# Eight layers of attention and experts in one kernel: the experts' first products are placed among the last steps of the attention ahead of them

## The chip, the cores and the metric

The kernel runs on the eight cores of one Trainium2 chip. Each core has five engines that run side by side, each through its own queue in order: TensorE (PE in the profile; PEld is its loading of weights), VectorE (DVE), ScalarE (ACT), GpSimd (POOL) and SyncE (SP), which here only issues transfers. They wait for one another by semaphores. The time is that of the slowest core, in microseconds on the device. The cores share nothing in this kernel: each has eight sequences of its own and all the weights.

## What is computed

The state x has 64 sequences of 128 tokens with 128 features, eight sequences to a core; a context of 77 tokens with 128 features belongs to each. Four pairs of a cross-attention and a feed-forward layer follow, each added to x. The change touches the end of the first two attentions and the start of the expert layers behind them:

```python
x = x + _L0_xattn_ref(_layernorm(x, axis=-1), ctx_1024, ...)   # 16 heads of 8
x = x + _L0_ffn_ref(_layernorm(x, axis=-1), ...)               # 8 experts, 2 chosen
x = x + _L1_xattn_ref(_layernorm(x, axis=-1), ctx_1024, ctx_1024, mask, ...)  # 16 heads of 64
x = x + _L1_ffn_ref(_layernorm(x, axis=-1), ...)               # 8 experts, 2 chosen, gated
...
# L0 experts
g = gelu(xt @ wg1 + bg1); probs = softmax(g @ wg2); gates = top 2 of probs
y = sum over e of gates[e] * (gelu(xt @ w_in[e]) @ w_out[e])
# L1 experts
probs = softmax(xt @ gate_w); gates = top 2, divided by their sum
y = sum over e of gates[e] * ((silu(xt @ gate_e) * (xt @ up_e)) @ down_e)
```

All experts are computed for every token; the gates of those not chosen are zero. Everything is in 32-bit floating point.

## The kernel before

There are eight phases: 0, 2, 4 and 6 are attentions, 1, 3, 5 and 7 the layers behind them. A batch b is one sequence of 128 tokens, NB = 8 of them. Each phase is a function that gives, for each engine, what it issues in a head (`tensor_head`, `scalar_head`, ...) and in a step (`tensor_step`, ...). `order_of_steps` lays them in a row for all engines alike: the steps of phase p, and head j of phase p+1 ahead of one of its last steps, so that the last head falls just ahead of the last step. No planner is there: what stands in a head or a step is the order on the engine. A TensorE instruction that waits holds all that is behind it.

In phases 0 and 2 (`attention`) a batch has G = 2 steps, so steps 0 to 15 compute scores. Step i computes the scores of its heads, turns (transposes) the normalised probabilities of step i−2 (L297), which ScalarE copies from PSUM in two halves (L444, L450), and multiplies them with the values (`value_product`, L320 in phase 0, L328 in phase 2); ScalarE copies that result (L460). Steps 16 and 17 only finish the last two steps, and step 18 the output of the last batch: a turn in phase 0 (L234), a product of eight matmuls in phase 2 (L237), which VectorE adds to x (L525 to L532, L530 and L532). The last exponential of the softmax is issued in step 15 (L477).

In phases 1 and 3 (`experts`) the heads do for batch 0 the transpose of the normalised x (`turn_x`, L1089), in phase 1 the gate's hidden product (L1094) with a Gelu on ScalarE (L1156), and the router's product (L1099, L1101); head 5 is the first product up. A product up (L1114) is four matmuls of 128 by 128 for two experts in phase 1, one in phase 3, into one of three PSUM banks, 0 to 2, by `n % UPS`. ScalarE applies Gelu (L1173) or Silu (L1177); in phase 3 VectorE multiplies the halves (L1213). A product down (L1126) follows two steps behind, and VectorE adds it to x times its gate (L1226). Banks 0 and 1 hold the attention's scores, 2 and 3 its turned probabilities, 6 and 7 its projections; `take` waits until the phase ahead has freed a bank.

The choice of experts is `Router`: `shift` (maximum of the logits and difference, VectorE, L999 and L1001), `exponential` (GpSimd, L1005), then 7 or 9 linked small VectorE instructions (L1015 to L1039) that end in the gates. The layer norm of a batch is `norm_begin` (two statistics, VectorE, L56 and L58), `norm_rstd` (GpSimd, L64 and L66) and `norm_end` (application, VectorE, L72). The two places of change are called the first handover (phase 0 to 1, about 69 to 90 us) and the second (phase 2 to 3, about 257 to 282 us).

```python
    def tensor_step(pe, n):
        b, u = divmod(n, UB)
        if n + LEAD < UB * NB:
            product_up(pe, *divmod(n + LEAD, UB), n + LEAD)
        if b + 1 < NB and u < 3:
            (turn_x, gate_hidden, route)[u](pe, b + 1)
        if n >= LAG:
            product_down(pe, (n - LAG) % UB, n - LAG)
```

## Time and profile before

| what | value |
|---|---|
| time, median of 3 runs | 784.83 us (784.33 to 786.28) |
| time of the profiled execution | 784.53 us |
| its slowest span, core 5 | 783.0 us |
| spans of the eight cores | 776.8 to 783.0 us |
| mean granted clock | 0.966 (core 5) to 0.973 (cores 1, 3) |
| TensorE busy on core 5 | 711.4 us, 91% |
| VectorE, ScalarE, GpSimd busy on core 5 | 483.5, 385.6, 132.7 us |

The span runs from the first to the last instruction of a core. A granted clock of 1 is 2.4 GHz for TensorE, 0.5 is 1.2 GHz. In a timeline a line can stand for several instructions (x8); a 32-bit product has two records for each matmul, a transpose has one, and the duration of a group of matmuls holds the drain of the last one. "Idle before" is the time the engine stood still ahead of the line and what released it.

### The profile page before, as it was taken

The page shows a single profiled execution, that of the slowest core. Times are in us where ns is not written, and L with a number is a line of the kernel's source. Part 1 is how long each engine was busy: PE and PEld are TensorE (multiplying, and loading weights), DVE is VectorE, ACT ScalarE, POOL GpSimd, SP SyncE. Part 2 cuts the span into 40 slices and gives each one's busy share as a digit, 9 for nine tenths or more (in the row PEclk, how much of TensorE's full clock was granted, in tenths as well). Part 3 has the DMA queues.
Part 4 walks back from the last instruction along what each step waited for, and adds up shares of the span by engine and source line. Part 5 has one row for each costly group of instructions (what it writes and reads, how often), then busy time and mean ns, then how long its engine had stood idle before and what let it go on. Part 6 is the DMA issues. An engine that isn't in the chain of part 4 may idle for free.

```text
span 783.0 us, 18448 instructions; the slowest of 8 cores (776.8 to 783.0 us)
## 1 busy us (share of the span) xinstructions
PE 711.4 (91%) x5797; PEld 601.0 (77%) x5797; DVE 483.5 (62%) x1381; ACT 385.6 (49%) x984; POOL 132.7 (17%) x218
## 2 busy tenths in 40 slices
PE   6998999989999799999999998798999999999854
PEld 5676999877788699999888887576777777677632
DVE  2898477698888667665334334573545656755673
ACT  2676333265565432223433433344877767666620
POOL 2210232200000121220001002651002111201110
PEclk9999799999999999999999999799999999999995
DMA  6930000000000020000000000000000000000000
GB/s 200 332 132 3 1 1 2 2 1 2 1 1 2 2 108 2 2 3 2 1 2 1 2 1 2 1 1 1 1 2 2 1 2 8 1 2 8 1 8 7
DMA packets 4373, 16.72 MB, mean 21 GB/s; under 512 B 684, under 2 KB 3309, under 8 KB 3514
## 3 DMA queue, kind: packets, MB, share of 16 engines
q1 hardware_dynamic: 4138, 15.48, 5.9%
q8 instruction: 51, 0.84, 0.4%
q14 instruction: 40, 0.33, 0.1%
q10 hardware_dynamic: 144, 0.08, 0.0%
HBM read 15.03 MB, written 0.52 MB: 20 GB/s over the span
## 4 chain that ended last, share of the span: by engine, by line
PE 67%; DVE 12%; issue 12%; ACT 5%; POOL 3%; DVEq 1%; DMA 0%; POOLq 0%; ACTq 0%
PE banks L1114 8%; PE banks L297 5%; PE banks L1126 4%; PE banks L791 4%; PE banks L237 4%; PE banks L834 3%; PE banks L219 3%; PE banks L226 3%; PE banks L223 2%; PE banks L275 2%; PE banks L320 2%; POOL r_ex L1005 2%; PE banks L811 2%; PE banks L784 2%; PE banks L1348 2%
## 5 line engine op out<-in xcount | busy, mean ns | idle before, releaser
L1114 PE MATMUL banks<-part_xn_t,w 128*128 128x128 f32 x768 | 104.2, 280 | 0.3 <-DVE part_h L1213 0.3
L1114 PEld LDWEIGHTS banks<-part_xn_t,w 128*128 128x128 f32 x768 | 95.8, 196 | 1.2 <-issue 1.2
L64 POOL TENSOR_SCALAR rstd<-moments 128x1 f32<-128x1 f32 x64 | 12.2, 190 | 457.3 <-DVE moments L58 457.0
L1126 PE MATMUL banks<-w,part_h 128*128 128x128 f32 x512 | 74.7, 279 | 0.0
L297 PE MATMUL banks<-constants,part_probs 128*77 128x128 f32 (+1 forms) x512 | 72.9, 278 | 0.2 <-issue 0.2
L297 PEld LDWEIGHTS banks<-constants,part_probs 128*77 128x77 f32 (+1 forms) x512 | 60.4, 148 | 9.4 <-issue 7.6
L1126 PEld LDWEIGHTS banks<-w,part_h 128*128 128x128 f32 x512 | 64.8, 192 | 0.9 <-issue 0.2
L1005 POOL TENSOR_TENSOR r_ex<-constants,r_shifted 128x8 f32<-128x8 f32 (+1 forms) x24 | 50.9, 2119 | 82.1 <-DVE r_shifted L1001 82.1
L642 DVE TENSOR_REDUCE part_peak<-banks 128x4 f32<-128x820 f32 (+1 forms) x48 | 44.8, 933 | 26.2 <-PE banks L275 21.3
L1226 DVE SCALAR_TENSOR_TENSOR x_all<-banks,part_gates,x_all 128x128 f32<-128x128 f32 x128 | 44.4, 347 | 22.0 <-PE banks L1126 16.9
L473 ACT ACTIVATE part_probs<-banks,part_minus_peak 128x205 f32<-128x205 f32 x128 | 53.4, 433 | 2.4 <-DVE part_minus_peak L651 2.4
L1177 ACT ACTIVATE part_silu<-banks 128x256 f32<-128x256 f32 x64 | 24.5, 383 | 52.2 <-PE banks L1114 45.7
L444 ACT ACTIVATE part_probs_t<-banks 77x512 f32<-77x512 f32 x64 | 37.9, 592 | 21.5 <-PE banks L297 21.3
L552 DVE TENSOR_TENSOR part_probs<-part_probs,part_recip 128x820 f32<-128x820 f32 (+1 forms) x48 | 45.1, 939 | 3.4
L450 ACT ACTIVATE part_probs_t<-banks 77x512 f32<-77x512 f32 (+1 forms) x64 | 38.0, 593 | 6.3 <-PE banks L297 6.3
L66 POOL TENSOR_TENSOR rstd<-rstd,constants 128x1 f32<-128x1 f32 x64 | 36.3, 567 | 10.1 <-POOL rstd L64 0.9
L834 PEld LDWEIGHTS banks<-v,part_probs_t 78*128 78x128 f32 x256 | 32.2, 192 | 7.4 <-issue 7.4
L834 PE MATMUL banks<-v,part_probs_t 78*128 78x65 f32 x256 | 32.2, 269 | 0.0
L549 DVE RECIPROCAL part_recip<-part_total 128x8 f32<-128x8 f32 (+1 forms) x64 | 12.0, 188 | 32.4 <-ACT part_probs L473 30.2
L324 PE MATMUL banks<-part_probs_t,part_v 77*64 77x128 f32 x256 | 28.8, 293 | 2.6 <-ACT part_probs_t L450 2.5
L275 PE MATMUL banks<-part_k_t,part_q_t 64*128 64x205 f32 x256 | 31.1, 360 | 0.0
L1213 DVE TENSOR_TENSOR part_h<-banks,part_silu 128x256 f32<-128x256 f32 x64 | 27.0, 421 | 6.1 <-ACT part_silu L1177 5.2
(242 smaller groups left out, 1562.4 us busy)
## 6 DMA issues: line engine op xcount, KB each, us to landing
w<-in_w SPq DMA_DIRECT2D x1, 3076.0 KB, 24.1
w<-in_w SPq DMA_DIRECT2D x1, 2064.0 KB, 12.9
w<-in_w SPq DMA_DIRECT2D x1, 2060.0 KB, 15.4
w<-in_w SPq DMA_DIRECT2D x1, 2049.5 KB, 28.3
w<-in_w SPq DMA_DIRECT2D x1, 2049.0 KB, 9.4
w<-in_w SPq DMA_DIRECT2D x1, 1160.0 KB, 30.2
x_all<-in_x SPq DMA_DIRECT2D x4, 128.0 KB, 7.0
out_x<-x_all SPq DMA_DIRECT2D x4, 128.0 KB, 1.7
```

The source lines that it names most:

```text
L275: last = nc.tensor.matmul(score[:, r, c * NK:(c + 1) * NK], q_t[par][rows, ch * S:(ch + 1) * S], k_t[par][rows, ch * NK:(ch + 1) * NK], st ...
L297: last = nc.tensor.transpose(pt[part][0:height, j * 128:(j + 1) * 128], p[:, r, keys], k.ident)
L444: nc.scalar.activation(probs_t[0:C, 0, :], pt[0][0:C, :], ACT.Copy).then_inc(t0_free, 1)
L450: nc.scalar.activation(probs_t[0:height, 1, :], pt[1][0:height, :], ACT.Copy).then_inc(t1_free, 1)
L473: last = nc.scalar.activation(p[:, r, c * NK:(c + 1) * NK], score[:, r, c * NK:(c + 1) * NK], ACT.Exp, bias=minus_peak[:, h:h + 1], scale= ...
L552: nc.vector.tensor_tensor(p, p, recip[0][:, :].rearrange("p (r s) -> p r s", r=2).unsqueeze(3).to_broadcast([S, 2, SL, NK]), ALU.mult).the ...
L642: nc.vector.tensor_reduce(peak[:, :].rearrange("p (r s) -> p r s", r=2), heads_of(raw, NK), AX, ALU.max).then_inc(peak_done, 1)
L834: last = nc.tensor.matmul(pv[:, r, c * VD:(c + 1) * VD], probs_t[gg][:, r, c * S:(c + 1) * S], v[vp][:, gg * HG + 2 * c + r, :], start=Tru ...
L1005: self.nc.gpsimd.tensor_tensor(self.ex, self.k.euler[:, 0:1].to_broadcast([128, self.e]), self.shifted, ALU.pow).then_inc(self.r.ex_ready, 1)
L1114: last = nc.tensor.matmul(up[n % UPS][:, j * 128:(j + 1) * 128], w_in[:, col:col + 128], xn_t[b % 2][:, :], start=True, stop=True)
L1126: last = nc.tensor.matmul(down[m % 2][:, i * 128:(i + 1) * 128], h[m % 4][:, (2 * i + c) * 128:(2 * i + c + 1) * 128], w_out[:, (u * PER + ...
L1226: nc.vector.scalar_tensor_tensor(out=row, in0=down[m % 2][:, i * 128:(i + 1) * 128], scalar=gates[bb % 2][:, e:e + 1], in1=row, op0=ALU.mu ...
```

## The change

`attention` of phases 0 and 2 calls a `fill` of the phase behind it in steps 16, 17 and 18, on TensorE, ScalarE and VectorE. What the fill does comes out of heads and first steps of the experts:

- TensorE (`first_ups`): up product 0 in step 16 (in phase 0 ahead of the value product, in phase 2 at the start of the step), up products 1 and 2 in step 17 behind the turned probabilities and ahead of the value product, and in step 18, ahead of the last output, the transpose of batch 1 and up product 3. They were in the last head and in the experts' steps 0, 1 and 2. Since banks 0 and 1 still hold scores in step 16, up product 0 goes to bank 7, and the others keep three banks in turn (`slot`).
- ScalarE (`first_hidden`): in step 16 the Gelu of the gate (phase 1) or an activation of one column with Silu (phase 3, which brings the table load with it) behind both copies; the first Gelu or Silu of the hidden layer in step 17 behind the copies, the second in step 18.
- VectorE (`first_product`): the statistics of batch 2's norm in step 16; the shift of the router in step 17 in phase 1, step 16 in phase 3; in phase 3 also, in step 17, the first hidden product, all gates of batch 0 and the second hidden product. The application of batch 2's norm goes to the experts' step 0.
- GpSimd does the norm of batch 2 ahead of the first exponential.

```diff
...
 def attention(k, z, phase, me, prev, sb, sem):
-    nc = k.nc
+    nc, following = k.nc, k.layers[(phase + 1) % PHASES]
     layer = {0: 0, 2: 1, 6: 3}[phase]
...
             project(0, i, before(-1, i))
     guest = k.guest if layer == 3 else None
+    fill = following.fill if layer != 3 else None
+    last_steps = (G * NB, G * NB + 1)
     def tensor_step(pe, i):
         b, g = divmod(i, G)
         if i == G * NB + 2:
+            if fill:
+                fill["tensor"](pe, 2)
             project(NB - 1, 0, before(NB + 1, 0))
...
             return
         if layer == 1:
+            if i == last_steps[0]:
+                fill["tensor"](pe, 0)
             in_slot(b, g, 0, project)
...
         if i >= 2:
             turn_probs(pe, g, i, 1)
+        if fill and i in last_steps[layer:]:
+            fill["tensor"](pe, i - G * NB)
         in_slot(b, g, 1, project)
...
             for gap in range(1, 3 if guest else 0):
                 guest.scalar(act, i, gap)
+            if fill:
+                fill["scalar"](act, 2)
             return
...
             act.wait_ge(t1_full, i - 1)
             nc.scalar.activation(probs_t[0:height, 1, :], pt[1][0:height, :], ACT.Copy).then_inc(t1_free, 1)
+        if fill and i in last_steps:
+            fill["scalar"](act, i - G * NB)
         in_slot(b, g, 1, evacuate_act)
...
             for gap in range(3, 6 if guest else 0):
                 guest.vector(dve, i, gap)
+            if fill:
+                fill["vector"](dve, i - G * NB)
             return
...
     UB = E // PER
     LEAD, LAG, UPS = 1, 2, 3
+    slot = lambda n: 7 if n == 0 else (n - 1) % UPS
     GATES_AT = (3, 4, 5, 5) if layer == 0 else (4, 5, 6, 7)
...
     h = [sb(f"h{i}", [128, 256 * PER]) for i in range(4)]
     gate_h = sb("gate_h", [128, 128])
+    silu_first = sb("silu_first", [128, 1])
     gates = [sb(f"gates{i}", [128, E]) for i in range(2)]
     router = Router(k, E, 2, layer == 1, ((0, 0), (NB, 7 * NB))[layer])
-    up = [k.psum[:, i, :] for i in range(UPS)]
+    up = lambda n: k.psum[:, slot(n), :]
     down = [k.psum[:, 3 + i, :] for i in range(2)]
...
         if u == 0:
             pe.wait_ge(xt_ready, b + 1)
-        if n < UPS:
-            take(pe, n)
+        if n <= UPS:
+            take(pe, slot(n))
         else:
...
         for j in range(4):
             col = u * 512 + j * 128
-            last = nc.tensor.matmul(up[n % UPS][:, j * 128:(j + 1) * 128], w_in[:, col:col + 128], xn_t[b % 2][:, :], start=True, stop=True)
+            last = nc.tensor.matmul(up(n)[:, j * 128:(j + 1) * 128], w_in[:, col:col + 128], xn_t[b % 2][:, :], start=True, stop=True)
         last.then_inc(up_full, 1)
...
         if j >= 2 and j < 5:
             (turn_x, gate_hidden, route)[j - 2](pe, 0)
-        if j >= 5:
-            product_up(pe, 0, j - 5, j - 5)
     def tensor_step(pe, n):
         b, u = divmod(n, UB)
-        if n + LEAD < UB * NB:
+        if UPS < n + LEAD < UB * NB:
             product_up(pe, *divmod(n + LEAD, UB), n + LEAD)
-        if b + 1 < NB and u < 3:
+        if b + 1 < NB and u < 3 and n > 0:
             (turn_x, gate_hidden, route)[u](pe, b + 1)
         if n >= LAG:
             product_down(pe, (n - LAG) % UB, n - LAG)
+    def first_ups(pe, part):
+        if part == 2:
+            turn_x(pe, 1)
+        for u in ((0,), (1, 2), (3,))[part]:
+            product_up(pe, 0, u, u)
     def x_out(act, b):
...
         if j == 0:
             act.wait_ge(k.loaded[phase], k.loads[phase])
-        if j in (2, 3):
-            (x_out, gate_act)[j - 2](act, 0)
+        if j == 2:
+            x_out(act, 0)
+    def first_hidden(act, part):
+        if part == 0 and layer == 1:
+            nc.scalar.activation(silu_first[:, :], k.ident[:, 0:1], ACT.Silu)
+        if part == 0:
+            gate_act(act, 0)
+        else:
+            hidden_out(act, part - 1)
     def scalar_step(act, n):
...
         if b == NB:
             return
+        if n > 1:
+            hidden_out(act, n)
+        if b + 1 < NB and u < 2:
+            (x_out, gate_act)[u](act, b + 1)
+    def hidden_out(act, n):
         act.wait_ge(up_full, n + 1)
...
             if n >= 4:
                 act.wait_ge(down_full, n - 3)
-            nc.scalar.activation(h[n % 4][:, :], up[n % UPS], ACT.Gelu).then_inc(h_ready, 1)
+            nc.scalar.activation(h[n % 4][:, :], up(n), ACT.Gelu).then_inc(h_ready, 1)
         else:
             if n >= 2:
                 act.wait_ge(h_ready, n - 1)
-            nc.scalar.activation(silu[n % 2][:, :], up[n % UPS][:, 0:256], ACT.Silu).then_inc(silu_ready, 1)
-        if b + 1 < NB and u < 2:
-            (x_out, gate_act)[u](act, b + 1)
+            nc.scalar.activation(silu[n % 2][:, :], up(n)[:, 0:256], ACT.Silu).then_inc(silu_ready, 1)
     def norm_begin(dve, b):
...
         if j < 4:
             (norm_begin, norm_end)[j % 2](dve, j // 2)
-        if j == 5:
-            router.shift(dve, logits, 0)
     def gate_part(dve, part, b):
...
         else:
             (router.probabilities, router.choice, router.renormal)[part](dve, b)
+    def hidden_product(dve, n):
+        if layer == 1:
+            dve.wait_ge(silu_ready, n + 1)
+            if n >= 4:
+                dve.wait_ge(down_full, n - 3)
+            nc.vector.tensor_tensor(h[n % 4][:, :], up(n)[:, 256:512], silu[n % 2][:, :], ALU.mult).then_inc(h_ready, 1)
+    def first_product(dve, part):
+        if part == 0:
+            norm_begin(dve, 2)
+        if part == 1 - layer:
+            router.shift(dve, logits, 0)
+        if part == 1 and layer == 1:
+            hidden_product(dve, 0)
+            for link in range(4):
+                gate_part(dve, link, 0)
+            hidden_product(dve, 1)
     def vector_step(dve, n):
         b, u = divmod(n, UB)
-        if b < NB and layer == 1:
-            dve.wait_ge(silu_ready, n + 1)
-            if n >= 4:
-
-                dve.wait_ge(down_full, n - 3)
-            nc.vector.tensor_tensor(h[n % 4][:, :], up[n % UPS][:, 256:512], silu[n % 2][:, :], ALU.mult).then_inc(h_ready, 1)
+        if b < NB and n > 1:
+            hidden_product(dve, n)
         if n >= LAG:
...
         if b == NB:
             return
-        if u == 0 and b + 2 < NB:
+        if u == 0 and 0 < b < NB - 2:
             norm_begin(dve, b + 2)
+        if n == 0:
+            norm_end(dve, 2)
         if u == 2 and b + 1 < NB:
...
             if (n - step) % UB == 0 and 0 < of < NB:
                 gate_part(dve, part, of)
-        if b == 0 and u < 2:
+        if b == 0 and u < 2 and layer == 0:
             for part in ((0, 1), (2, 3))[u]:
                 gate_part(dve, part, 0)
-        if u == UB - 2 and b + 2 < NB:
+        if u == UB - 2 and 0 < b < NB - 2:
             norm_end(dve, b + 2)
...
             norm_rstd(k, pool, n0 + j // 2)
         if j == 5:
+            norm_rstd(k, pool, n0 + 2)
             router.exponential(pool, 0)
     def gpsimd_step(pool, n):
         b, u = divmod(n, UB)
-        if u == 0 and b + 2 < NB:
+        if u == 0 and 0 < b < NB - 2:
             norm_rstd(k, pool, n0 + b + 2)
...
     me.head = dict(tensor=tensor_head, scalar=scalar_head, vector=vector_head, gpsimd=gpsimd_head)
     me.step = dict(tensor=tensor_step, scalar=scalar_step, vector=vector_step, gpsimd=gpsimd_step)
-    me.released = {i: [(h_ready, UB * NB)] for i in range(UPS)}
+    me.fill = dict(tensor=first_ups, scalar=first_hidden, vector=first_product)
+    me.released = {i: [(h_ready, UB * NB)] for i in range(UPS)} | {7: [(h_ready, 1)]}
     me.released |= {3: [(x_step, E * NB)], 4: [(x_step, E * NB)], 5: [(xt_ready, NB), router.shift_done(NB - 1)]}
```

TensorE, first handover, from the second half of step 16's turns on. Before (L234 turns an output, L1099 is the router's product, L1094 the gate's):

```order
L297 MATMUL banks<-constants,part_probs 77x128 x4
L320 MATMUL banks<-part_probs_t,part_v 32x128 x8
L1099 MATMUL banks<-w_gate,part_gate_h 128x8
L297 MATMUL banks<-constants,part_probs 77x128 x8
L320 MATMUL banks<-part_probs_t,part_v 32x128 x8
L1114 MATMUL banks<-part_xn_t,w 128x128 x4
L234 MATMUL banks<-constants,part_o_t 128x128
L1114 MATMUL banks<-part_xn_t,w 128x128 x4
L1089 MATMUL banks<-constants,xn 128x128
L1114 MATMUL banks<-part_xn_t,w 128x128 x4
L1094 MATMUL banks<-part_xn_t,wg 128x128
```

Now (L1130 is the up product, L1105 the transpose, L1110 and L1115 gate and router):

```order
L297 MATMUL banks<-constants,part_probs 77x128 x4
L1130 MATMUL banks<-part_xn_t,w 128x128 x4
L320 MATMUL banks<-part_probs_t,part_v 32x128 x8
L1115 MATMUL banks<-w_gate,part_gate_h 128x8
L297 MATMUL banks<-constants,part_probs 77x128 x8
L1130 MATMUL banks<-part_xn_t,w 128x128 x8
L320 MATMUL banks<-part_probs_t,part_v 32x128 x8
L1105 MATMUL banks<-constants,xn 128x128
L1130 MATMUL banks<-part_xn_t,w 128x128 x4
L234 MATMUL banks<-constants,part_o_t 128x128
L1110 MATMUL banks<-part_xn_t,wg 128x128
```

One up product has moved ahead of the value product of step 16, two ahead of that of step 17, one ahead of the turn of the last output, and the three small products of batch 1 follow one another with one up product among them.

ScalarE, first handover, from the last exponential of the softmax on. Before (L1156 is the gate's Gelu, L444 and L450 the copies):

```order
L477 ACTIVATE part_probs<-part_probs 128x616
L1156 ACTIVATE part_gate_h<-banks,w_gate 128x128
L444 ACTIVATE part_probs_t<-banks 77x512
L450 ACTIVATE part_probs_t<-banks 77x512
L460 ACTIVATE part_o_t<-banks 64x128
L444 ACTIVATE part_probs_t<-banks 77x512
L450 ACTIVATE part_probs_t<-banks 77x512
L460 ACTIVATE part_o_t<-banks 64x128
L1173 ACTIVATE part_h<-banks 128x512
L1151 ACTIVATE part_xn_t<-banks 128x128
L1173 ACTIVATE part_h<-banks 128x512
```

Now (L1177 is the gate's Gelu, L454 and L460 the copies, L1209 the hidden layer's Gelu):

```order
L489 ACTIVATE part_probs<-part_probs 128x616
L454 ACTIVATE part_probs_t<-banks 77x512
L460 ACTIVATE part_probs_t<-banks 77x512
L1177 ACTIVATE part_gate_h<-banks,w_gate 128x128
L472 ACTIVATE part_o_t<-banks 64x128
L454 ACTIVATE part_probs_t<-banks 77x512
L460 ACTIVATE part_probs_t<-banks 77x512
L1209 ACTIVATE part_h<-banks 128x512
L472 ACTIVATE part_o_t<-banks 64x128
L1209 ACTIVATE part_h<-banks 128x512
L1172 ACTIVATE part_xn_t<-banks 128x128
```

The gate's Gelu now stands behind the two copies of step 16, and the first hidden Gelu ahead of the output copy of step 17.

VectorE, second handover, right behind the shift of batch 0. Before (L530 and L532 add the output, L1213 is the hidden product):

```order
L530 TENSOR_TENSOR part_y<-banks,part_ybias 128x128
L532 TENSOR_TENSOR x_all<-x_all,part_y 128x128
L1213 TENSOR_TENSOR part_h<-banks,part_silu 128x256
L56 BN_STATS stats<-x_all 128x6
L58 BN_AGGR moments<-stats 128x2
L1015 TENSOR_REDUCE r_total<-r_ex 128x1
L1016 RECIPROCAL r_recip<-r_total 128x1
L1017 TENSOR_SCALAR r_p<-r_ex,r_recip 128x8
L1021 MAX r_top<-r_p 128x8
L1022 MAX_INDEX r_index<-r_top,r_p 128x8
L1213 TENSOR_TENSOR part_h<-banks,part_silu 128x256
L1026 TENSOR_REDUCE r_total<-r_top 128x1
```

Now, right behind the same shift (L1244 is the hidden product):

```order
L1244 TENSOR_TENSOR part_h<-banks,part_silu 128x256
L1029 TENSOR_REDUCE r_total<-r_ex 128x1
L1030 RECIPROCAL r_recip<-r_total 128x1
L1031 TENSOR_SCALAR r_p<-r_ex,r_recip 128x8
L1035 MAX r_top<-r_p 128x8
L1036 MAX_INDEX r_index<-r_top,r_p 128x8
L1040 TENSOR_REDUCE r_total<-r_top 128x1
L1041 RECIPROCAL r_recip<-r_total 128x1
L1045 TENSOR_TENSOR r_hot<-constants,r_index 128x16
L1049 SCALAR_TENSOR_TENSOR r_weighed<-r_hot,r_recip,r_top 128x16
L1053 TENSOR_REDUCE part_gates<-r_weighed 128x8
L1244 TENSOR_TENSOR part_h<-banks,part_silu 128x256
```

The first hidden product and the gates now stand ahead of the addition of the last output, which comes behind the second hidden product.

## Rows read from the trace of the kernel before

**Rows 1.** which core: span in us and mean granted clock, view of all cores

```profile
core 1: 777.2 us, clock 0.973
...
core 5: 783.0 us, clock 0.966
core 6: 782.4 us, clock 0.966
```

**Rows 2.** core 5, TensorE, timeline: start, duration, line, operation, [idle before, releaser]

```profile
69.24 0.33 PE L1089 MATMUL banks<-constants,xn 128*128 128x128 f32 x1
...
77.20 1.07 PE L320 MATMUL banks<-part_probs_t,part_v 77*32 77x128 f32 x16 [2.67 <-ACT part_probs_t L450]
```

**Rows 3.** core 6, TensorE, timeline, first transpose of the experts

```profile
70.55 0.33 PE L1089 MATMUL banks<-constants,xn 128*128 128x128 f32 x1
```

**Rows 4.** core 1, TensorE, timeline of the first handover

```profile
69.02 0.33 PE L1089 MATMUL banks<-constants,xn 128*128 128x128 f32 x1
...
82.28 0.27 PE L234 MATMUL banks<-constants,part_o_t 128*128 128x128 f32 x1
82.39 1.06 PE L1114 MATMUL banks<-part_xn_t,w 128*128 128x128 f32 x8
83.28 0.27 PE L1089 MATMUL banks<-constants,xn 128*128 128x128 f32 x1
...
85.54 1.14 PE L1126 MATMUL banks<-w,part_h 128*128 128x128 f32 x8
...
89.26 0.30 PE L1089 MATMUL banks<-constants,xn 128*128 128x128 f32 x1
```

**Rows 5.** core 5, stretches: start:end length, busy by engine, then PEclk, DMA, GB/s

```profile
78.00:80.00 2.00, 2.00 (x15) 1.80 (x10) 0.39 (x2) 0.52 (x2) 0.57 (x1) 0.59 0.04 8
88.00:90.00 2.00, 2.00 (x18) 2.00 (x17) 1.23 (x6) 1.07 (x3) 0.05 (x1) 0.85 0.01 4
262.00:264.00 2.00, 1.22 (x6) 1.25 (x7) 1.82 (x4) 0.94 (x2) 0.00 (x0) 0.67 0.00 0
```

**Rows 6.** core 1, a stretch of the pause in the first handover, same columns

```profile
76.00:78.00 2.00, 1.02 (x17) 0.85 (x17) 0.07 (x1) 0.73 (x2) 0.00 (x0) 1.00 0.03 8
```

**Rows 7.** core 5, ScalarE, timeline of the first handover

```profile
74.32 1.28 ACT L1156 ACT_TABLE_LOAD   x1
75.62 0.37 ACT L1156 ACTIVATE part_gate_h<-banks,w_gate 128x128 f32<-128x128 f32 x1
...
76.36 0.59 ACT L450 ACTIVATE part_probs_t<-banks 77x512 f32<-77x512 f32 x1
```

**Rows 8.** core 6, TensorE, timeline of the second handover

```profile
264.06 2.02 PE L237 MATMUL banks<-w,part_o_t 128*128 128x128 f32 x16 [0.84 <-ACT part_o_t L460]
...
271.27 1.09 PE L328 MATMUL banks<-part_probs_t,part_v 77*64 77x128 f32 x16 [0.99 <-ACT part_probs_t L450]
...
278.01 0.69 PE L1126 MATMUL banks<-w,part_h 128*128 128x128 f32 x4
279.00 1.13 PE L1114 MATMUL banks<-part_xn_t,w 128*128 128x128 f32 x8 [0.29 <-DVE part_h L1213]
...
281.54 0.61 PE L1126 MATMUL banks<-w,part_h 128*128 128x128 f32 x4
...
282.88 0.61 PE L1126 MATMUL banks<-w,part_h 128*128 128x128 f32 x4
```

**Rows 9.** core 1, VectorE, timeline of the first handover

```profile
82.72 0.36 DVE L525 TENSOR_TENSOR part_y<-banks,part_recip 128x64 f32<-128x64 f32 x2 [3.75 <-PE banks L234]
...
83.39 0.29 DVE L56 BATCH_NORM_STATS2 stats<-x_all 128x6 f32<-128x128 f32 x1
...
83.88 0.16 DVE L1015 TENSOR_REDUCE r_total<-r_ex 128x1 f32<-128x8 f32 x1
...
88.38 0.23 DVE L1001 TENSOR_SCALAR r_shifted<-banks,r_peak 128x8 f32<-128x8 f32 x1
88.55 0.35 DVE L72 TENSOR_SCALAR xn<-x_all,moments,rstd 128x128 f32<-128x128 f32 x1
```

6 lines of the change are left out of this document (3 added, 3 removed).

## The prediction

> **What bounds the kernel now.** I read first the view of all cores, because the time is that of the slowest. Core 5 takes 783.0 us with a mean granted clock of 0.966, core 6 takes 782.4, but core 1 takes 777.2 with 0.973 [rows 1]. Next I looked in the timelines for the moment at which each core begins the first handover: the transpose of the experts' first x. It comes at 69.24 us on core 5, 70.55 on core 6, 69.02 on core 1 [rows 2 to 4]. What follows that transpose takes 783.0 − 69.24 = 713.8 us, 782.4 − 70.55 = 711.9 and 777.2 − 69.02 = 708.2. All do the same work, so something after 69 us costs cores 5 and 6 some 5.6 and 3.7 us more than core 1.
>
> The view by stretches names it. On core 5 the clock of TensorE falls from 2.4 to 1.2 GHz inside 78 to 80 us (mean 0.59, so some 1.64 us of the two are at half) and comes back inside 88 to 90 (0.85, some 0.6 us at half): with the 8 us between, 10.2 us at half speed. It falls again inside 262 to 264 [rows 5]. Ahead of the first fall TensorE had stood idle for 2.67 us, waiting for ScalarE's copy of the turned probabilities [rows 2]. On core 1 the clock stays at 1.00 in 76 to 78 us, with TensorE busy in 1.02 of 2.00 us [rows 6], and in the rest of both handovers. So the same pause costs some cores a fall and others none, and the slowest cores are those that fell.
>
> The pauses themselves have three causes. In the first handover ScalarE loads a table for 1.28 us (74.32 us) and computes the gate's hidden layer (75.62) ahead of the copy (76.36) for which TensorE waits [rows 7]. In the second, TensorE waits 0.84 us for an output of the attention and 0.99 us for a copy, with the experts' products queued behind these waits [rows 8]. Third, VectorE: from 82.72 to 88.38 us on core 1 it does the sums of the last batch, the norm of batch 2, the choice of experts for batch 0 and the first additions, and only then the shift and the norm that the next transpose waits for; that transpose starts at 89.26 [rows 4, 9]. In the second handover this queue delays the hidden product: TensorE waits 0.29 us for it at 279.00 [rows 8]. Outside these places the kernel is bound by TensorE, so what is saved here should arrive at the end.
>
> **First handover, on a core whose clock stays up.** Moved on ScalarE: table load and gate stand behind both copies. That frees the copies of 1.28 us and of about 0.3 us of the gate, so the value product moves from 77.20 to about 75.55 in core 5's times. The first up product fills the hole: one such product takes 83.28 − 82.39 = 0.89 us [rows 4]. But the routing product behind now waits for the gate, which comes 1.0 us earlier instead of 1.6: copies end at 75.3, load to 76.6, gate to 77.0, product at 77.2 where it was 78.2. That is a new wait of 0.65 us, and everything on TensorE's queue stands behind it. Then eight turns, two up products (1.78 us) and the last value product: the two products need more than the copies that they cover (about 1.0 us), which gives back 0.6. With the transpose and the fourth up product behind, the turn of the last output stands at 82.1, against 82.28 + 0.22 = 82.5 now (core 5 runs 0.22 after core 1). So VectorE's chain begins only 0.4 us earlier. It loses the norm's two statistics (83.39 to 83.88, 0.49 us) and gains the application of a norm (about 0.27, estimated from the next start behind such a row), 0.2 less in sum, so its shift comes 0.6 us earlier. The norm is no longer behind it, which spares another 0.4 [rows 9]. The transpose that now starts at 89.26 should start at 88.2: **1.0 us**. TensorE will have about 1.1 us of idle time ahead of it, and shorter waits behind the transpose of batch 1, since its three small products are no longer spread between up products. Bounds: 0.4 if only the earlier start of the chain counts, 1.9 if VectorE's chain were not the bound and all that TensorE gains by the first down product counted (85.54 now, about 83.6 then).
>
> **Second handover, clock up (core 6).** The first up product (0.89) goes into the 0.84 us before the output product, which stays at 264.06 within 0.05. The next two take 1.78 us where TensorE now waits 0.99 (some 1.2 with the drain of the turns ahead), so the value product of 271.27 comes at 271.9. Behind it, up to the first down product at 278.01, stand now four up products, the output product (its row says 2.02 us with the drain; I count 1.8) and two small ones; one up product remains. So the down product should come at 271.9 + 1.0 (value product) + 0.1 + 0.9 + 1.8 + 0.15 = 275.85, **2.15 us** earlier. The load of the Silu table, 1.28 us by the row of the other load, stands behind the second copy and ahead of an output copy. It is hidden: TensorE's value product of that step is running meanwhile, and the copy had waited for it. Without that cover it would cost up to 1.3. Then VectorE: from the first to the third down product it is now 281.54 − 278.01 = 3.53 us, against twice the steady 282.88 − 281.54 = 1.34 us, 0.85 us lost. With the gates of batch 0 done during the value product this loss should go: **0.85 us** more. What is late next there is the second hidden product, queued behind the nine links of the gates, which wait for GpSimd's exponential, itself now behind a norm: I put its end at 275.2, and TensorE wants it at 276.3, 1.1 us of slack. Bounds of the second handover: 1.8 (the two holes alone) to 3.5.
>
> The other edits cost nothing: bank 7 is free long before the up product (its last reader, the values' evacuation, is steps back), the depth of the three up banks is unchanged, and one activation of one column is added behind the table load.
>
> **Sum.** Idle time: 1.0 + 2.15 + 0.85 = 4.0 us on every core. Clock: with the 2.67 us pause cut to 0.3 and 0.65, and the 0.84 us of the second handover filled, no stretch as empty as those ahead of the falls remains, so I take both falls as gone on all cores. Then every core is core 1 minus 4.0, apart from its start: 708.2 − 4.0 = 704.2 us from the first transpose. The latest starter, core 6, gives 70.55 + 704.2 = 774.75. The profiled execution took 784.53 with a slowest span of 783.0, so 1.5 lie around it: 776.3 us. It stood 0.3 under the median of 784.83, within the spread of the runs, so I leave **776.3**. Against its own 784.53 that is 8.2 us: 4.0 of idle time, the rest clock.
>
> A rule of the Trainium skill speaks against moving loads about. The page "ScalarE: Activation LUTs", section "What ACT_TABLE_LOAD costs", says that a switch of tables costs a drain of about 1.38 us beside the load. By it the gate would be 1.4 us later in the first handover, and the sum some 1.4 to 2.8 us higher. The trace doesn't agree: the gate starts at 75.62, 0.02 us after the load of 1.28 us that began at 74.32 [rows 7].
>
> **The rivals.** (a) The falls stay on a late core. For it: the first handover keeps a pause of 1.1 us and several of 0.3 to 0.85, and whether a core falls has differed between cores with the same pause. Against it: core 1 kept its clock with half its time idle [rows 6]. Then the slowest is 776.3 + 3.7 = 780.0 with the first fall, 781.9 with both (5.6). 12 in 100.
> (b) VectorE's chain takes all: in the first handover nothing is won, in the second only the two holes (1.8), clock kept: 776.3 + 2.2 = 778.5. For it: the chain was gapless already. 8 in 100.
> (c) Slower. The fill spreads the pause rather than removing it, and TensorE stays at half speed longer, now with up products at 1.8 us each ahead of the value products on which ScalarE and VectorE depend. If the low stretch of the first handover doubles to 20 us and the second takes 10 us, the rates of now (3.7 us per 10.2) give 776.3 + 7.4 + 3.7 = 787.4, and beyond 789 if the later fall near 490 us lengthens too. It decides if the clock falls before the value product of step 16. Against it: the work ahead of that product is now dense. 3 in 100.
> (d) The change doesn't move what it says: the load stays ahead of the copies, or the weights are not there. Then the first handover is as now, with its fall, and only the second wins its 3.0: 784.5 − 3.0 = 781.5. 3 in 100.
> (e) The load costs more where it stands now than its row shows, up to once more its 1.28 us in each handover, with the gate and an output copy late by that: 776.3 + 2.6 = 778.9 at most. The page named above would give this. 4 in 100.
> The forecast itself, 775.3 to 777.6, has 70 in 100.
>
> **How the numbers follow.** The range takes the bounds 1.8 to 5.4 of the idle sum (774.9 to 778.5), with (b), (e) and the lower part of (a): 774.8 to 779.6. Some 0.3%, 2.4 us, is what a measurement of this kernel can tell from no change. Under 782.5 lie the forecast and all of (a), (b), (d), (e): 0.95 with a rest for what I don't see; within 0.3%: 0.03; slower: 0.02.
>
> **What the profile after would show.** Clock: 1.00 on all cores between 70 and 92 and between 250 and 275 us. ScalarE: the load behind the two copies. TensorE: from the transpose of batch 0 to that of batch 2 it is 89.26 − 69.02 = 20.24 us on core 1 and becomes 19.2; the pause of 2.67 is gone, with a new wait of about 0.65 before the routing product and about 1.1 before the transpose of batch 2. Second handover: from the output product to the first down product, now 278.01 − 264.06 = 13.95 us, 11.8, and the next two down products 1.34 apart. All eight spans within 3.5 us of each other, set by their starts. I am wrong if a low clock remains in either handover, if the hidden product waits on GpSimd's exponential, or if the up products ahead delay the value products by more than they fill.

## The result, and the profile after

The changed kernel takes **777.58 us** (median of 4 runs, 775.98 to 778.0), the kernel before 784.9 beside it: ratio 0.9901, 95% interval 0.9889 to 0.9913, 7.3 us less. That is 1.3 us above the 776.3 of the prediction. The profiled execution of the changed kernel took 778.0 us, with core 2 the slowest. Some executions of these kernels were 20 to 100 us longer, with a lower clock on cores of one die, and all times here leave them out.

The view of all cores, three of eight lines, against [rows 1]:

```profile
core 1: 771.9 us, clock 0.979
core 2: 776.4 us, clock 0.968
core 7: 771.9 us, clock 0.981
```

TensorE in the first handover, core 2 (the timeline: start, duration, line, idle before with its releaser), against [rows 2 to 4]:

```profile
70.90 0.33 PE L1105 MATMUL banks<-constants,xn 128*128 128x128 f32 x1
...
76.03 1.06 PE L1130 MATMUL banks<-part_xn_t,w 128*128 128x128 f32 x8
77.32 1.07 PE L320 MATMUL banks<-part_probs_t,part_v 77*32 77x128 f32 x16 [0.23 <-ACT part_probs_t L460]
78.89 0.36 PE L1115 MATMUL banks<-w_gate,part_gate_h 128*128 128x8 f32 x2 [0.51 <-ACT part_gate_h L1177]
...
80.03 1.95 PE L1130 MATMUL banks<-part_xn_t,w 128*128 128x128 f32 x16
...
83.97 0.27 PE L234 MATMUL banks<-constants,part_o_t 128*128 128x128 f32 x1
...
85.36 0.36 PE L1115 MATMUL banks<-w_gate,part_gate_h 128*128 128x8 f32 x2 [0.61 <-ACT part_gate_h L1177]
85.59 1.13 PE L1142 MATMUL banks<-w,part_h 128*128 128x128 f32 x8
...
90.22 0.30 PE L1105 MATMUL banks<-constants,xn 128*128 128x128 f32 x1 [0.81 <-DVE r_shifted L1015]
...
98.64 0.30 PE L1105 MATMUL banks<-constants,xn 128*128 128x128 f32 x1 [0.36 <-DVE xn L72]
```

The first up product (76.03) stands where TensorE paused for 2.67 us; 0.23 of the pause is left. The transpose of batch 2 comes 90.22 − 70.90 = 19.32 us after the first (20.24 on core 1 before). But the next one comes 98.64 − 90.22 = 8.42 later, where it was 8.04 (97.30 − 89.26), again behind a wait. ScalarE's load and gate now follow the copies [rows 7]:

```profile
76.49 0.58 ACT L460 ACTIVATE part_probs_t<-banks 77x512 f32<-77x512 f32 x1
77.09 1.28 ACT L1177 ACT_TABLE_LOAD   x1
78.38 0.37 ACT L1177 ACTIVATE part_gate_h<-banks,w_gate 128x128 f32<-128x128 f32 x1
```

VectorE there, core 2, against [rows 9]:

```profile
79.63 0.23 DVE L1015 TENSOR_SCALAR r_shifted<-banks,r_peak 128x8 f32<-128x8 f32 x1
84.42 0.36 DVE L537 TENSOR_TENSOR part_y<-banks,part_recip 128x64 f32<-128x64 f32 x2 [4.56 <-PE banks L234]
...
89.84 0.23 DVE L1015 TENSOR_SCALAR r_shifted<-banks,r_peak 128x8 f32<-128x8 f32 x1
...
91.96 0.16 DVE L1029 TENSOR_REDUCE r_total<-r_ex 128x1 f32<-128x8 f32 x1 [0.92 <-POOL r_ex L1019]
...
97.93 0.35 DVE L72 TENSOR_SCALAR xn<-x_all,moments,rstd 128x128 f32<-128x128 f32 x1
```

The shift of batch 1 starts 89.84 − 70.90 = 18.94 us after the first transpose, against 88.38 − 69.02 = 19.36: 0.42 earlier. From that shift to the norm of batch 3 it takes 97.93 − 89.84 = 8.09 us; on core 1 before it was 96.47 − 88.38 = 8.09. That chain has its own length, and the 4.56 us of idle VectorE ahead of it are used by nobody.

The second handover, TensorE on core 2, against [rows 8]:

```profile
258.32 1.09 PE L328 MATMUL banks<-part_probs_t,part_v 77*64 77x128 f32 x16 [1.26 <-ACT part_probs_t L460]
259.35 1.16 PE L1130 MATMUL banks<-part_xn_t,w 128*128 128x128 f32 x8
260.34 1.95 PE L237 MATMUL banks<-w,part_o_t 128*128 128x128 f32 x16
...
264.15 1.09 PE L328 MATMUL banks<-part_probs_t,part_v 77*64 77x128 f32 x16 [0.99 <-ACT part_probs_t L460]
...
272.23 0.69 PE L1142 MATMUL banks<-w,part_h 128*128 128x128 f32 x4
272.76 1.06 PE L1130 MATMUL banks<-part_xn_t,w 128*128 128x128 f32 x8
273.65 0.61 PE L1142 MATMUL banks<-w,part_h 128*128 128x128 f32 x4
...
274.99 0.61 PE L1142 MATMUL banks<-w,part_h 128*128 128x128 f32 x4
```

From the output product to the first down product: 272.23 − 260.34 = 11.89 us (13.95 before). The next two are 1.42 and 1.34 apart. The clock, in the view by stretches of core 2 (the granted clock is the third figure from the end), against [rows 5]:

```profile
76.00:78.00 2.00, 1.76 (x23) 1.60 (x23) 1.79 (x7) 1.98 (x3) 0.00 (x0) 1.00 0.00 0
78.00:80.00 2.00, 1.50 (x18) 1.25 (x14) 0.71 (x4) 1.03 (x4) 0.74 (x2) 1.00 0.03 8
88.00:90.00 2.00, 1.41 (x13) 1.21 (x11) 1.58 (x11) 0.37 (x1) 0.00 (x0) 1.00 0.00 0
262.00:264.00 2.00, 1.17 (x11) 0.93 (x9) 1.32 (x4) 1.16 (x3) 0.00 (x0) 1.00 0.00 0
```

It is 1.00 in both handovers on all eight cores.

**Three stretches** serve from here on, each read from a core's timeline: A, from the first transpose of phase 1 to that of phase 3; B, from there to the first down product of phase 3; C, from there to the core's end. Before: A is 184.3 us on cores 1 and 3 and 188.0 to 188.1 on the six that fell, B 19.4 (20.8 to 21.0 on the four that fell again), C 504.4 to 504.7. After, on all eight: A 183.83 to 183.91, B 17.42, C 503.0 to 504.3. So the change won **0.44 us** in A without the clock, 3.7 to 3.8 more on a core that fell, and 1.98 in B.

The second handover goes on winning in C. Core 1 before, from the first down product to the transposes of batches 2 and 3, and below it after:

```profile
272.73 0.69 PE L1126 MATMUL banks<-w,part_h 128*128 128x128 f32 x4
...
282.02 0.30 PE L1089 MATMUL banks<-constants,xn 128*128 128x128 f32 x1 [0.23 <-issue]
...
293.34 0.30 PE L1089 MATMUL banks<-constants,xn 128*128 128x128 f32 x1
```
```profile
268.83 0.69 PE L1142 MATMUL banks<-w,part_h 128*128 128x128 f32 x4
...
276.95 0.27 PE L1105 MATMUL banks<-constants,xn 128*128 128x128 f32 x1
...
288.07 0.30 PE L1105 MATMUL banks<-constants,xn 128*128 128x128 f32 x1
```

The transpose of batch 2 comes 9.29 us behind the down product before and 8.12 after, that of batch 3 20.61 before and 19.24 after: **1.4 us** won, on all eight cores alike.

### The profile page after: what moved, and what is told of

Its sections match the earlier page's. It is cut to its first block, busy times and chain, and to the rows that moved or that the text cites. A ratio compares the mean times of both kernels' runs of the same rounds, so it can differ in the third digit from the quotient of the medians.

```text
span 776.4 us, 18451 instructions; the slowest of 8 cores (771.9 to 776.4 us)
## 1 busy us (share of the span) xinstructions
PE 709.0 (91%) x5797; PEld 598.5 (77%) x5797; DVE 483.2 (62%) x1381; ACT 384.9 (50%) x985; POOL 132.7 (17%) x218
## 4 chain that ended last, share of the span: by engine, by line
PE 68%; DVE 12%; issue 11%; ACT 4%; POOL 3%; DVEq 1%; DMA 0%; POOLq 0%; ACTq 0%
PE banks L1130 8%; PE banks L297 6%; PE banks L1142 4%; PE banks L805 4%; PE banks L237 4%; PE banks L848 4%; PE banks L219 3%; PE banks L226 3%; PE banks L223 2%; PE banks L275 2%; POOL r_ex L1019 2%; PE banks L825 2%; PE banks L255 2%; PE banks L320 2%; PE banks L798 2%
## 5 line engine op out<-in xcount | busy, mean ns | idle before, releaser
L1130 PE MATMUL banks<-part_xn_t,w 128*128 128x128 f32 x768 | 101.5, 275 | 0.0
L1130 PEld LDWEIGHTS banks<-part_xn_t,w 128*128 128x128 f32 x768 | 93.4, 192 | 0.2 <-issue 0.2
L1213 ACT ACTIVATE part_silu<-banks 128x256 f32<-128x256 f32 x64 | 24.5, 383 | 52.0 <-PE banks L1130 49.0
L454 ACT ACTIVATE part_probs_t<-banks 77x512 f32<-77x512 f32 x64 | 37.8, 591 | 19.8 <-PE banks L297 19.6
L460 ACT ACTIVATE part_probs_t<-banks 77x512 f32<-77x512 f32 (+1 forms) x64 | 37.9, 592 | 6.1 <-PE banks L297 6.0
L1244 DVE TENSOR_TENSOR part_h<-banks,part_silu 128x256 f32<-128x256 f32 x64 | 27.0, 422 | 7.6 <-ACT part_silu L1213 6.9
```

The lines of the kernel that those rows point to most:

```text
L454: nc.scalar.activation(probs_t[0:C, 0, :], pt[0][0:C, :], ACT.Copy).then_inc(t0_free, 1)
L460: nc.scalar.activation(probs_t[0:height, 1, :], pt[1][0:height, :], ACT.Copy).then_inc(t1_free, 1)
L1130: last = nc.tensor.matmul(up(n)[:, j * 128:(j + 1) * 128], w_in[:, col:col + 128], xn_t[b % 2][:, :], start=True, stop=True)
```

## The experiments

All are compared with the kernel before in the same session (785.0 to 785.4 us). "Low" is the time at half speed: twice (1 − clock) times the length, summed over stretches of 2 us.

| run | time, us | ratio, 95% interval | A, us | low in the handovers |
|---|---|---|---|---|
| 1 first handover only | 781.4 | 0.9947 to 0.9973 | 183.8 | none; second 3.4 on two cores |
| 2 second handover only | 780.4 | 0.9935 to 0.9964 | 184.2; 186.9; 188.0 | first none, 6.8 or 10.2; second none |
| 3 idle products, nothing moved | 782.0 | 0.9957 to 0.9985 | 184.2 | none |
| 4 statistics eight steps later | 776.8 | 0.9881 to 0.9910 | 183.4 | none |
| 5 start filled | 776.9 | 0.9888 to 0.9918 | 183.8 | second 3.4 on one core |
| 6 gates in VectorE's pause | 775.0 | 0.9859 to 0.9890 | 181.9 | none |
| 7 statistics in VectorE's pause | 775.0 | 0.9862 to 0.9899 | 182.1 | none |
| 8 gate ahead of the copies | 778.3 | 0.9907 to 0.9934 | 184.9; 186.5 | first 3.4 on five cores |
| 9 six, with idle products | 773.5 | 0.9835 to 0.9862 | 181.9 | none |
| 10 ScalarE's part alone in the first | 779.8 | 0.9916 to 0.9944 | 185.6 to 186.1 | first 6.8 on all eight |
| 11 no early Silu | 777.6 | 0.9875 to 0.9907 | 183.9 | none |
| 12 ten, with idle products | 777.7 | 0.9888 to 0.9918 | 183.3 | none |

**Runs 1 and 2: one handover each.** FILLED is (0,) in run 1 and (1,) in run 2; the experts of the other pair are written as before.

```diff
-    fill = following.fill if layer != 3 else None
+    fill = following.fill if layer in FILLED else None
```

> Only the first handover is filled; the second is as in the kernel before. By my theory (two separate falls of the clock, and little idle time won in the first handover because VectorE's chain keeps its own length) no core falls to 1.2 GHz in the first handover, the stretch from the first transpose of the experts to that of the second handover takes 183.9 us on every core (184.3 before where the clock stayed up, 188.1 where it fell), and the fall of 3.4 us in the second handover stays on some cores. From the first transpose to the end: 707.8 us, 709.4 with the second fall; time 780 to 781.8. Rival: the second fall comes from the first one (the chip is slow to recover), then it goes as well and the time is 779.9 on all; rival two: the whole gain of the change sits in the first handover, then 778.

> Only the second handover is filled; the first is as before. By my theory the late cores keep the fall of 10.2 us in the first handover (188.1 us between the two transposes) and lose that of the second. From the second handover's output product to the first down product it takes 11.9 us (13.95 before), the next down products come 1.34 apart, and a core takes 708.7 us from its first transpose to the end where the first fall stays, 705 where the clock stays up. Time 780.3 to 781.3. Rival: the second handover holds all of the idle time won and a fall there is independent, time under 779; rival two: its up products only displace other work, time above 783.

Both times came as expected. Run 1: A 183.8 on all, and cores 5 and 7 still fall in the second handover (B 21.0 there, 19.4 elsewhere). Run 2: B 17.42 and the down products 1.42 and 1.34 apart on all, while seven cores still fall in the first, two of them for 6.8 us and not 10.2; the core with the latest first transpose (core 1, 70.48 us) is the one that doesn't. So a fall in one handover doesn't need one in the other. The halves bring 3.9 and 4.9 us of the session's 785.3, more than the 7.3 of both together: the time is that of the slowest core, and its start and later falls differ from one execution to the next. From the first transpose to the end, the mean of the eight cores falls by 2.9 and 4.2 us, and by 6.9 with both; there the halves nearly add up.

**Run 3: the clock alone.**

```diff
+    def idle_products(pe):
+        pe.wait_ge(w_free[1], turns.total[1])
+        for _ in range(8 if layer == 0 else 4):
+            nc.tensor.matmul(k.psum[:, 7, 0:128], k.ident, k.ident, start=True, stop=True)
...
+        if (layer, i) in IDLE_AFTER_TURNS:
+            idle_products(pe)
```

> The kernel before, with nothing moved: eight products of the constant identity with itself, which nobody reads, go into TensorE's pause of 2.67 us in the first handover, and four and four into its waits of 0.84 and 0.99 us in the second. It takes the clock apart from the idle time. By my theory (an empty stretch brings the clock down) both falls go on every core, each core takes what core 1 took, 708.2 us from its first transpose to the end, and the time is 70.6 + 708.2 + 1.5 = 780.3 (779.5 to 781). Rival: the clock falls for another reason (what the die draws, or the start of the core); then the falls stay and the time is 784.5 to 785.5, the added products costing up to 1 us.

The clock is 1.00 in both handovers on all cores and A 184.2: with nothing moved, work that nobody needs takes the falls away. The time missed by 1.7 us. From first transpose to the issue of the last store core 1 needs 775.70 − 70.89 = 704.81 us, as before (773.79 − 69.02 = 704.77), but from that issue to the end it is 780.2 − 775.7 = 4.5 us where it was 3.4. Those 1.1 us lie behind the last store's issue, on all eight cores (4.3 to 4.8 us for 3.4); why the store ended later is open. So the clock is worth 3.3 us of the measured time, and some 4.4 without the late store, an estimate.

**Runs 4, 6 and 7: VectorE's chain.** Run 4 runs the statistics of the context (`late = n - 8`) in later steps. Runs 6 and 7 put work behind the shift of step 17, into the 4.56 us, and take it out of the steps where it stood:

```diff
+        if part == 1 and layer == 0:        # run 6
+            for link in range(4):
+                gate_part(dve, link, 0)
...
+        if part == 1 and layer == 0:        # run 7
+            for early in range(9):
+                k.apart.prepare(dve, early)
```

> The changed kernel with one thing moved on VectorE: the constant row's memset and the eight statistics of the context rows, work for a later phase, stand eight steps later (their normalisation two steps later), so that VectorE's first eight steps of the experts hold none of them. If VectorE's chain from one shift to the next norm (8.09 us before and after the change) is what gives the first handover's gain back, TensorE's waits of 0.81 us before the transpose of batch 2 and of 0.36 us before that of batch 3 go, the stretch between the two handovers' first transposes falls from 183.9 to 182.8 us and the time by 0.8 to 1.2 us against the changed kernel, to 776.5. Rival: GpSimd's exponential, not VectorE's queue, sets the chain; then both waits stay within 0.2 us and the time is that of the changed kernel, 777.6.

> The changed kernel with the four links of batch 0's gates (2.2 us of VectorE) placed where VectorE idles 4.56 us in the first handover, right behind the shift, as the change does it in the second handover. If VectorE's chain from the last output turn to the shift of batch 1, and from it to the next norm, is what limits the first handover, TensorE's waits of 0.81 and 0.36 us go, the transpose of batch 2 comes 18.5 us after that of batch 0 (19.3 in the changed kernel), the next 8.0 us later (8.42), the stretch between the handovers' first transposes takes 182.7 us (183.9), and the time falls by 1.1 us to 776.5. Rival: as with the statistics moved later, another link takes back half and the stretch takes 183.4.

> The changed kernel with the constant row's memset and the eight statistics of the context rows (about 3 us of VectorE) placed in the same 4.56 us in which VectorE idles, and not in the experts' steps at all. With these statistics moved eight steps later only 0.47 of 1.17 us arrived, since they lengthened the chain of the later batches; if that is the reason, here the whole of it arrives: waits before the transposes of batches 2 and 3 gone, and 182.7 us between the handovers' first transposes (183.9 in the changed kernel, 183.4 with the statistics later). Time 776.4. Rival: the later payback comes from elsewhere; then 183.4 again.

In run 4 both waits go (18.48 and 8.09 us from transpose to transpose), but A loses only 0.5: the later batches then carry the statistics, and from batch 3 to batch 7 the lead of 1.17 us over the changed kernel shrinks to 0.7. The time, 776.8, was as expected, the stretch was not. Runs 6 and 7 give more than expected: 181.9 and 182.1, that is 1.95 and 1.76 us less than in the changed kernel. From the transpose of batch 2 to that of batch 3 it is then 7.70 us (run 6), where it was 8.04 before and 8.42 after the change: VectorE's chain had held back the early batches before the change too. VectorE in run 6, core 2:

```profile
76.30 0.23 DVE L1015 TENSOR_SCALAR r_shifted<-banks,r_peak 128x8 f32<-128x8 f32 x1
78.42 0.16 DVE L1029 TENSOR_REDUCE r_total<-r_ex 128x1 f32<-128x8 f32 x1 [1.89 <-POOL r_ex L1019]
...
81.09 0.36 DVE L537 TENSOR_TENSOR part_y<-banks,part_recip 128x64 f32<-128x64 f32 x2 [0.46 <-PE banks L234]
...
84.56 0.23 DVE L1015 TENSOR_SCALAR r_shifted<-banks,r_peak 128x8 f32<-128x8 f32 x1
```

The gates fit between shift and output turn with 0.46 us to spare, and the shift of batch 1 starts 84.56 − 67.57 = 16.99 us after the first transpose (18.94 in the changed kernel).

**Runs 8, 10 and 12: the parts of the first handover.** Run 8 undoes ScalarE's part (the gate in `scalar_head`, j = 3, for phase 1). Run 10 makes it alone, with the second handover filled. Run 12 adds idle products to run 10: four, two and four ahead of its three waits.

```diff
+        if layer == 0 and i == G * NB:      # run 10
+            following.fill["scalar"](act, 0)
...
+        if layer == 0 and i >= G * NB:      # run 12, besides
+            idle_products(pe, 4)
```

> The changed kernel with ScalarE's part of the first handover undone: table load and gate stand ahead of the copies again, the up products stay where the change put them. The first up product then fills 0.9 of the pause of 2.67 us. By my theory the value product comes 1.5 us later than in the changed kernel, the wait of 0.5 us before the routing product goes, so all behind is 0.9 us later (184.8 us between the handovers' first transposes), and 0.9 us of filling is enough to keep the clock up. Time 778.5. Rival: the pause of 1.8 us that is left still brings the clock down on some cores; then 188 us on those, and 781.

> The second handover as the change has it, and in the first one ScalarE's part alone: table load and gate behind the two copies, with the up products, the norm of batch 2 and the shift where they were before. If the up products ahead of the last value product hold back VectorE's chain, this does better than the whole change where the clock stays up: everything behind the routing product 0.97 us earlier than in the kernel before, so 183.3 us between the handovers' first transposes (184.3 before, 183.9 in the changed kernel). But TensorE's idle time in the first handover is only 0.9 us less than before, as much as in the run with the gate left ahead, so some cores should still fall for 3.4 us and lose 1.6. Time 777 to 778.8. Rival: the up products were what won the 0.44 us, and without them the stretch is 184.3.

> The run with ScalarE's part alone, in which all eight cores fell for 6.8 us in the first handover, with ten idle products in TensorE's three waits there (four before the value product of step 16, two before the routing product, four before the value product of step 17). It shows what moving ScalarE's gate is worth without the clock, and so what the moved up products and the norm do to the idle time. By my theory no core falls, and the stretch between the handovers' first transposes takes 183.3 us, 0.6 less than in the changed kernel, since no up product stands ahead of the last output turn; time 776.8. Rival: the up products were what won the 0.44 us of idle time; then 184.3 and 778.

Run 8: 184.9 on the three cores that kept their clock (184.8 expected), and the rival holds for the other five, which fell for 3.4 us behind this pause on core 0:

```profile
77.77 1.12 PE L320 MATMUL banks<-part_probs_t,part_v 77*32 77x128 f32 x16 [1.78 <-ACT part_probs_t L460]
```

Run 10: shorter pauses than before, and yet all eight cores fall, for 6.8 us. Core 1, timeline and stretches:

```profile
74.63 1.07 PE L321 MATMUL banks<-part_probs_t,part_v 77*32 77x128 f32 x16 [1.13 <-ACT part_probs_t L461]
76.20 0.36 PE L1119 MATMUL banks<-w_gate,part_gate_h 128*128 128x8 f32 x2 [0.51 <-ACT part_gate_h L1183]
...
78.73 1.92 PE L321 MATMUL banks<-part_probs_t,part_v 77*32 77x128 f32 x16 [0.94 <-ACT part_probs_t L461]
```
```profile
76.00:78.00 2.00, 1.55 (x10) 1.17 (x10) 0.39 (x2) 0.89 (x4) 0.69 (x1) 0.85 0.03 8
78.00:84.00 6.00, 5.27 (x32) 4.90 (x33) 0.85 (x4) 1.35 (x3) 0.96 (x1) 0.50 0.00 0
```

I had expected some cores to fall, for 3.4 us, and 777 to 778.8; it was 779.8. Run 12 shows what the fall hid: with the clock up, A is 183.3, as forecast. So ScalarE's part alone wins 1.0 us of idle time in A, and the rest of the change there (up products ahead of the last output turn, norm moved) gives 0.6 of it back: the output turn stands 83.97 − 70.90 = 13.07 us behind the first transpose in the changed kernel, 80.17 − 67.89 = 12.28 in run 12. What the up products bring is the clock, and idle products do that as well. The time of run 12, 777.7 (775.8 to 777.7), is 0.9 above what I expected and no better than the changed kernel's; 0.6 us is about what the starts and later falls of single executions hide.

**Run 11: the load of the Silu table.**

```diff
-        if part == 0 and layer == 1:
-            nc.scalar.activation(silu_first[:, :], k.ident[:, 0:1], ACT.Silu)
```

> The changed kernel without the one-column Silu activation behind the copies of step 16 of the second attention: the table load of 1.28 us then falls right ahead of the first hidden Silu, one step later. By my theory the load is hidden in either place: the first hidden product comes up to 1.3 us later, the gates and the second hidden product about 0.9, still ahead of the down product that wants it, and from the second handover's first transpose to its first down product it stays at 17.4 us; time 777.5. Rival: the load is only free where the change has put it; then 0.9 to 1.3 us more, 18.5 and 778.7.

B stays at 17.42 us and the time at 777.6. The load moved by one step, to right ahead of the first hidden Silu: it starts 263.96 − 251.51 = 12.45 us behind the second handover's first transpose on core 1, and 263.92 − 254.81 = 9.11 in the changed kernel. The second hidden product then starts 268.81 − 251.51 = 17.30 us behind that transpose (271.05 − 254.81 = 16.24 in the changed kernel), which uses 1.06 us of some 1.3 of slack and costs nothing. So the one-column Silu of the change wins nothing either.

**Runs 5 and 9: the start.** Not foreseen: on cores that start the experts late the clock is low between 12 and 24 us. Core 2 of the changed kernel, whose first transpose comes at 70.90, and below it core 7, 67.34, in the view by stretches:

```profile
14.00:16.00 2.00, 2.00 (x7) 1.35 (x5) 0.53 (x2) 0.05 (x1) 0.00 (x0) 0.50 1.05 301
```
```profile
14.00:16.00 2.00, 0.87 (x4) 0.67 (x5) 1.90 (x4) 0.57 (x2) 0.00 (x0) 1.00 0.98 338
```

Run 5 puts idle products there, run 9 joins them to run 6 and puts five more ahead of a value product of the second handover.

```diff
+        if layer == 0 and name == "q" and b < 2:
+            idle_products(2)
...
+        if layer == 0 and n < 3:
+            idle_products((6, 3, 4)[n])
```

> The changed kernel with 17 products of the constant identity with itself, read by nobody, in TensorE's waits of the first 20 us (two ahead of each of the first two query projections, six, three and four ahead of the first three scores). The starts of the experts' first transpose, 67.3 to 70.9 us, go with the low clock between 12 and 24 us: 67.3 to 67.7 where it stays up, 68.4 to 69.4 with 3.4 or 6.8 us at half, 70.3 to 70.9 with 10.2. If an empty stretch causes it, no core is at half between 12 and 24 us, the first transpose comes at 67.4 to 68.0 on all eight, and the time is 68.0 + 704.6 + 1.6 = 774.2 (773.6 to 775.2). Rival: what differs is when a core gets its inputs; then the starts stay spread and the time is 777.6.

> Batch 0's gates in VectorE's pause (as in the run with the gates alone, 775.0) together with the 17 idle products in the waits of the first 20 us, and five more ahead of the last value product but two of the second attention, where TensorE still waits 1.26 us and where one core of the run with the start filled fell. By my theory the clock stays up from the start to the third attention on every core, the experts' first transpose comes at 67.5 to 69.0 us (67.3 to 71.2 without), and from there it is 702.4 to 703.1 us: time 69.0 + 702.9 + 1.6 = 773.5. Rival: the later falls near 480 and 725 us grow by what the earlier ones shrink (a core that was never slowed meets them at another moment); then the time stays at 775.0.

In run 5 no core is low before 24 us, and the first transposes come at 67.5 to 69.0 us instead of 67.3 to 70.9. On core 2 of the changed kernel it takes 70.90 − 10.09 = 60.81 us from TensorE's first transpose of all to that of the experts, on core 7 67.34 − 9.18 = 58.16: the low clock costs 2.65 us there. What spread is left in run 5 comes from the inputs: on seven cores the experts begin 58.3 us behind the first transpose of all, which comes at 9.18 us on core 4 and at 10.69 on core 5; core 1 needs 59.8, since VectorE waits there for the transfer of the bias rows. The time missed by 2.7 us (776.9 for 774.2), for several reasons. The latest core begins at 69.0 us and not at 68.0. The last store takes 4.3 to 4.9 us from its issue to the end on seven cores, as in run 3, for 3.4 in the changed kernel; that too is open. And core 4 fell in the second handover (B 19.2 us), behind a wait that the change does not fill:

```profile
255.05 1.09 PE L336 MATMUL banks<-part_probs_t,part_v 77*64 77x128 f32 x16 [1.41 <-ACT part_probs_t L468]
```

Run 9 fills it: no fall in either handover, A 181.9, 773.5 us as forecast. Its profiled execution took 777.45, with core 5 late by the transfer of the bias rows at the start (a pause of 2.89 us on TensorE and 6.8 us low behind it); the other five took 773.3 to 774.5. Run 9 beats both kernels, by 12 and 4 us. The Trainium skill, page "TensorE: Matmul & The Clock Gate", section 'Part 1: The HAM clock gate (the "warmup" mystery)', says of the low clock at a kernel's start that its length differs from run to run and that it costs under 1% of a span. The low stretches here, though they begin only at 12 us, agree on both; but 2.65 us at the start are a third of what the change won, because the slowest core sets the time.

## Why the prediction was right, and where not

The time was forecast at 776.3 (775.3 to 777.6) and came at 777.6, at the upper end. For the profiled execution, 778.0, the 1.7 us above 776.3 are: start of the slowest core 70.90 for 70.55, 0.35; A 183.9 for 183.3, 0.6; B 17.42 for 17.25, 0.15; C 504.2 for 504.5 − 0.85 = 503.65, 0.55; around the span 0.1.

- **Clock, right.** Both falls are gone on all eight cores of the changed kernel. Run 3 shows that an empty TensorE causes them. Less right is why: I looked at the longest pause, and took core 1's busy half as the argument against rival (a). Run 10, without the up products, fell on all cores with no pause over 1.13 us; run 8, with them but with ScalarE's gate ahead of the copies, fell on five behind a pause of 1.78. It takes both parts of the change, or idle products, to keep the clock up. In the second handover there is little to spare: core 4 of run 5 fell.
- **First handover, the step that failed.** The parts were near: the pause 0.23 (0.3), the new wait 0.51 (0.65), the wait before the transpose of batch 2 0.81 (1.1), that transpose 19.32 us behind the first (19.2). Wrong was to book its 1.0 us as won. Only 0.42 of it was an earlier shift; the rest was a norm taken out of the way, and the next norm comes 8.09 us after the shift, as it did before the change. A won 0.44 us, my lower bound (0.4), and the step "The transpose that now starts at 89.26 should start at 88.2: 1.0 us" should have been followed one batch further. Runs 6 and 7 show the chain as the bound; rival (b), nothing won here, came nearer for this half than the forecast.
- **Missed beside it.** Two small ones. The output turn came 0.19 us earlier, not 0.4. "Shorter waits behind the transpose of batch 1" was wrong: the routing product of batch 1 waits 0.61 us for the gate (85.36).
- **Second handover, right, and a little more.** 11.89 us for 11.8; B won 1.98 for 2.15; the next two down products take 2.76 us for 3.53, 0.77 won for 0.85. What I had not looked for is that the win grows behind them: to 1.17 us by the transpose of batch 2, where a wait of 0.23 us is gone too, and to 1.37 by that of batch 3. In all the handover won 3.3 us for 3.0. The second hidden product was done at 271.4 and wanted at 272.76: 1.3 us of slack for my 1.1. The load is hidden, and run 11 shows it a step later as well.
- **Idle time in sum:** 0.44 + 1.98 + 1.37 = 3.8 us for 4.0, and core 1 went from 708.2 to 704.4, just that. That the sum came so near is in part luck: 0.56 too much in the first handover stands against 0.35 too little in the second.
- **The spans** lie within 4.5 us, not 3.5: the starts differ by 3.6, and on cores 2, 4 and 6 the fall near 725 us is 6.8 us low for 3.4, worth 0.9 of C (504.2 to 504.3 for 503.4 on core 5).
- **Rivals (c), (d) and (e)** did not occur. On (e): gate and first Silu start 0.01 us after a load of 1.28 us (78.38 after 77.09, 265.21 after 263.92), so the drain of 1.38 us, from the Trainium skill's page "ScalarE: Activation LUTs", "What ACT_TABLE_LOAD costs", is not seen in either place.

## What to carry to other kernels

A gain at one instruction counts only when the chain of the engine that feeds it is followed to the next round: here the shift-to-norm chain of 8.09 us took back what a moved norm had won, and moving 2.2 us of it into a pause of the same engine won four times as much as the change did there. Where a clock falls behind pauses, what fills them can matter less than that they are filled: in the first handover the clock gave 3.7 to 3.8 us to a core that fell, the moved work 0.44. How much a fall costs can be tried first with products that nobody reads. Where the slowest core sets the time, look at the first 25 us of each core before the place that is edited.

## What the runs showed of the chip that I had not expected

The same pauses bring the clock down on one core and not on another: behind 2.67 us of pause (the kernel before) six cores fell and two did not, behind 1.78 us (run 8) five fell and three did not, and behind pauses of 1.13, 0.51 and 0.94 us (run 10) all eight did. The low stretches lasted 3.4, 6.8 or 10.2 us, and the 6.8 us of run 10 cost A 185.6 − 183.3 = 2.3 us and up, the 10.2 us of before 3.7 to 3.8. I have no property of a core that tells which one falls; that stays open, as do the later falls near 484 and 725 us, whose length still moves C by up to 1.3 us.
